# A decoder layer with routed experts: where the token numbers of the last scatters come from, and how many buffers the finished rows have

**Trace summary.** One profiled execution on the slowest core, in us unless ns is written; L12 is line 12 of the kernel. 1 busy time (PEld: TensorE's weight loads), 2 busy tenths in 40 slices (PEclk: granted clock), 3 DMA queues, 4 the chain that ended last, 5 costly groups with the idle time before them and its releaser, 6 DMA issues.

```text
span 1182.1 us, 30682 instructions
## 1 busy us (share of the span) xinstructions
PE 917.4 (78%) x11050; PEld 818.4 (69%) x11051; DVE 829.6 (70%) x2501; ACT 713.6 (60%) x1192; POOL 427.4 (36%) x519
## 2 busy tenths in 40 slices
PE   3888888888669999999999999720005999999991
PEld 2677776777548878888888888510005999999991
DVE  3587878778748888888888888484003777777772
ACT  3666667566358766777666775420003788888881
POOL 3142423323310110000100000513772777777774
PEclk9898889889879999999999999555557999999996
DMA  5930000000010000000010000000112322322310
GB/s 161 210 67 19 18 9 18 9 18 18 1 23 13 12 17 18 12 11 11 11 22 11 0 1 1 1 0 25 53 55 61 71 70 59 74 65 61 72 43 0
DMA packets 91569, 41.98 MB, mean 36 GB/s; under 512 B 46146, under 2 KB 87372, under 8 KB 91524
## 3 DMA queue, kind: packets, MB, share of 16 engines
q1 hardware_dynamic: 86532, 32.83, 13.0%
q0 software_dynamic: 4992, 8.54, 2.3%
HBM read 20.57 MB, written 16.57 MB: 31 GB/s over the span
## 4 chain that ended last, share of the span: by engine, by line
PE 47%; DVE 22%; ACT 13%; issue 9%; POOL 6%; DMA 0%; DVEq 0%; POOLq 0%; ACTq 0%; SPq 0%
PE psum L446 8%; PE psum L448 7%; PE psum L447 7%; PE psum L693 7%; PE psum L548 5%; POOL xd L401 5%; DVE at L955 4%; ACT XTa L766 4%; DVE X L1032 3%; PE psum L699 3%; PE psum L534 3%; ACT qz L766 3%; DVE mx L939 3%; PE psum L525 2%; DVE st L1022 2%
## 5 line engine op out<-in xcount | busy, mean ns | idle before, releaser
L446 PE MATMUL psum<-XTa,qz 128*128 128x128 f16 x768 | 146.2, 226 | 38.1 <-ACT XTa L766 38.1
L955 DVE TENSOR_TENSOR at<-psum,rc 64x32 f32<-64x32 f32 (+1 forms) x768 | 153.5, 200 | 14.4
L780 ACT ACTIVATE pr<-psum 128x512 f32<-128x512 f32 x192 | 114.1, 594 | 78.7 <-PE psum L525 77.6
L939 DVE TENSOR_REDUCE mx<-psum 128x8 bf16<-128x512 f32 x192 | 132.9, 692 | 29.2 <-PE psum L448 23.6
L784 ACT ACTIVATE pt<-psum 128x512 f32<-128x512 f32 x192 | 113.3, 590 | 61.5 <-PE psum L534 61.1
L448 PE MATMUL psum<-XTa,qz 128*128 128x128 f16 x768 | 146.7, 227 | 0.0
L447 PE MATMUL psum<-XTa,qz 128*128 128x128 f16 x768 | 146.7, 227 | 0.0
L446 PE MATMUL psum<-cth,W 128*128 128x128 f16 x384 | 68.6, 222 | 85.5 <-DMA cth<-xd 85.5
L1122 DVE TENSOR_TENSOR qkl<-pr,qkh 128x1024 f16<-128x1024 f32 x46 | 56.8, 1235 | 111.1 <-ACT pr L857 111.1
L856 ACT ACTIVATE qkh<-psum 128x1024 f16<-128x1024 f32 x46 | 47.1, 1023 | 140.1 <-PE psum L448 140.1
L345 POOL CAST mbf<-mraw 128x512 bf16<-128x512 uint8 x16 | 9.8, 613 | 322.7 <-PE psum L448 322.7
(11 more groups left out here) (198 smaller groups left out, 2936.3 us busy)
## 6 DMA issues: line engine op xcount, KB each, us to landing
xd<-blank SPq DMA_DIRECT2D x1, 6072.0 KB, 36.9
X<-xd SPq DMA_DIRECT2D x23, 264.0 KB, 3.0
X<-x_dram SPq DMA_DIRECT2D x16, 256.0 KB, 2.8
wst<-w_dram SPq DMA_DIRECT2D x16, 256.0 KB, 2.7
cin<-ctx_in_dram SPq DMA_DIRECT2D x16, 256.0 KB, 2.9
out_dram<-X,dest POOLq DMA_INDIRECT x92, 2.4
mraw<-mask_dram SPq DMA_DIRECT2D x32, 32.0 KB, 2.6
xd<-XTa,pos POOLq DMA_INDIRECT x64, 2.3
```

The source lines that it names most:

```text
L446: nc.tensor.matmul(out_, lh, rh, start=start, stop=False, **kw)
L780: nc.scalar.activation(pr[u % 2][:], SC[u % 2][:], ACT.Exp).then_inc(s["ex"], 1)
L939: nc.vector.tensor_reduce(mx[u % 2][:], SC[u % 2][:].rearrange("p (r k) -> p r k", k=S), AX.X, ALU.max).then_inc(s["mx"], 1)
L955: m = nc.vector.tensor_tensor(dst, src, r, ALU.mult)
```

**Timings so far.**

- time, median of 3: 1183.73 us
- profiled execution: its own time: 1184.67 us
- profiled execution: span: 1182.1 us
- TensorE (PE) busy: 917.4 us, 78% of the span
- VectorE (DVE) busy: 829.6 us, 70%
- ScalarE (ACT) busy: 713.6 us, 60%
- GpSimd (POOL) busy: 427.4 us, 36%
- output scatters (POOL L425): 92, 94.8 us
- share of the 16 DMA engines, software queue: 2.3%

**Task.**

```python
x = _layernorm(x + self_attention(x))            # 8 heads, blocks of 64 tokens
x = _layernorm(x + cross_attention(x, ctx, mask))  # 16 heads
x = _layernorm(x + ffn(x))

def ffn(x):                                      # x: 128 x 64 x 128, that is 8192 tokens of 128
    logits = jnp.einsum('btd,ed->bte', x, Wr)    # 8 experts
    probs = jax.nn.softmax(logits, axis=-1)
    topk_vals, topk_idx = jax.lax.top_k(probs, 2)
    router_weights = topk_vals / topk_vals.sum(-1, keepdims=True)
    gate = jnp.einsum('btk,btke->bte', router_weights, jax.nn.one_hot(topk_idx, 8))
    h = jax.nn.silu(jnp.einsum('btd,efd->btef', x, W1))   # 512 wide
    y = jnp.einsum('btef,edf->bted', h, W2)
    return jnp.einsum('bte,bted->btd', gate, y)
```

**Patch.** The finished rows get eight buffers in place of four, by parity of the turn, each with a semaphore of its own. `dest` exists twice, and SyncE loads the token numbers from `xd` straight into it, for turn j + 1 after the scatters of turn j - 1 have landed. Both copies on GpSimd, `held` and their semaphores are gone, and so is GpSimd's wait for the scatters of the turn before.

```diff
-        zo = [Xw[:, 2 * GTOK + n * D:2 * GTOK + (n + 1) * D] for n in range(4)]
+        zo = [[Xw[:, 8 * GTOK + (4 * i + n) * D:8 * GTOK + (4 * i + n + 1) * D] for n in range(4)] for i in range(2)]
-        row_token = [v.bitcast(U32).rearrange("p (t c) -> p t c", c=RW)[:, :, D + 2] for v in row]
-        held = sb("held", [P, 2, 4], U32)
-        dest = sb("dest", [P, 4], U32)
+        dest = [sb(f"dest{i}", [P, 4, 2], I32) for i in range(2)]
...
-        put = [sem(f"put{n}") for n in range(4)]
+        ld_i = [sem(f"ld_i{n}") for n in range(2)]
+        put = [[sem(f"put{i}{n}") for n in range(4)] for i in range(2)]
...
+            def load_places(j, i):
+                sp.dma_start(dest[i][:], xd_r[bass.ds(j, 1), :, :, D + 2:RW].rearrange("o p t c -> p (o t) c")).then_inc(ld_i[i], 16)
+
             def turn(j, i):
                 for m in range(2):
                     wait_apart(sp, f_h, 4 * j + 2 * m + 2, ld_w, 96)
                     load(2 * j + m + 4, 2 * i + m)
                 wait_apart(sp, f_z, 4 * j + 4, ld_w, 96)
-                wait_apart(sp, f_id, j + 1, ld_w, 96)
+                wait_apart(sp, f_xs, j + 1, ld_w, 96)
                 load_rows(j + 2, i)
+                if not first_group(j):
+                    again(j, i)
+
+            def again(j, i):
+                for k in range(4):
+                    wait_apart(sp, put[1 - i][k], 8 * (j + i), ld_w, 96)
+                load_places(j + 1, 1 - i)
...
             load_rows(1, 1)
+            for i in range(2):
+                load_places(i, i)
             turn(0, 0)
...
+            again(NJ - 2, 1)
...
                 nc.gpsimd.tensor_tensor(xa[i], row16[i][:, :, 0:D], row16[i][:, :, D:2 * D], ALU.add).then_inc(f_xs, 1)
-                nc.gpsimd.tensor_copy(held[:, i, :], row_token[i]).then_inc(f_id, 1)
...
                 nc.gpsimd.tensor_tensor(nmr[:], mneg[:], rstd[:], ALU.mult).then_inc(f_nm, 1)
-                if not first_group(j):
-                    for k in range(4):
-                        wait_apart(pool, put[k], 16 * j, pool_ready, POOL_READY)
-                wait_apart(pool, f_id, j + 1, pool_ready, POOL_READY)
-                nc.gpsimd.tensor_copy(dest[:], held[:, i, :]).then_inc(f_go, 1)
-                wait_apart(pool, f_go, j + 1, pool_ready, POOL_READY)
                 if more:
                     take(j + 2, i)
+                wait_apart(pool, ld_i[i], 8 * (j - i) + 16, pool_ready, POOL_READY)
                 for k in range(4):
...
-                    nc.gpsimd.indirect_dma_start(out=out_rows, out_offset=bass.IndirectOffsetOnAxis(ap=dest[:, k:k + 1], axis=0), in_=zo[k],
-                                                 in_offset=None, bounds_check=TOK - 1, oob_is_err=False).then_inc(put[k], 16)
+                    nc.gpsimd.indirect_dma_start(out=out_rows, out_offset=bass.IndirectOffsetOnAxis(ap=dest[i][:, k, 0:1].bitcast(U32), axis=0), in_=zo[i][k],
+                                                 in_offset=None, bounds_check=TOK - 1, oob_is_err=False).then_inc(put[i][k], 16)
...
-                    if not first_group(j):
-                        act.wait_ge(put[k], 16 * j)
-                    m = nc.scalar.activation(zo[k], zr[half][:, k, :], ACT.Identity, bias=nmr[:, k:k + 1], scale=rstd[:, k:k + 1])
+                    if not (isinstance(j, int) and j < 2):
+                        act.wait_ge(put[half][k], 8 * (j - half))
+                    m = nc.scalar.activation(zo[half][k], zr[half][:, k, :], ACT.Identity, bias=nmr[:, k:k + 1], scale=rstd[:, k:k + 1])
```

More of the change, by code:

```diff
@@ L211, in program @@
         sent = [sem(f"sent{n}") for n in range(NT // SEG)]
-        f_h, f_si, f_s, f_sl, f_y, f_xs, f_id, f_a, f_z, f_st, f_ag, f_mv, f_rs, f_nm, f_fin, f_go = (sem(n) for n in (
-            "f_h f_si f_s f_sl f_y f_xs f_id f_a f_z f_st f_ag f_mv f_rs f_nm f_fin f_go".split()))
+        f_h, f_si, f_s, f_sl, f_y, f_xs, f_a, f_z, f_st, f_ag, f_mv, f_rs, f_nm, f_fin = (sem(n) for n in (
+            "f_h f_si f_s f_sl f_y f_xs f_a f_z f_st f_ag f_mv f_rs f_nm f_fin".split()))
         ld_t = [sem(f"ld_t{n}") for n in range(4)]
         ld_r = [sem(f"ld_r{n}") for n in range(2)]
-        put = [sem(f"put{n}") for n in range(4)]
+        ld_i = [sem(f"ld_i{n}") for n in range(2)]
+        put = [[sem(f"put{i}{n}") for n in range(4)] for i in range(2)]
         xd_v = xd.bitcast(F16).rearrange("(n r) c -> n r c", r=2 * P)
@@ L424, in give @@
                         wait_apart(pool, f_fin, 2 * j + k // 2 + 2, pool_ready, POOL_READY)
-                    nc.gpsimd.indirect_dma_start(out=out_rows, out_offset=bass.IndirectOffsetOnAxis(ap=dest[:, k:k + 1], axis=0), in_=zo[k],
-                                                 in_offset=None, bounds_check=TOK - 1, oob_is_err=False).then_inc(put[k], 16)
-            nc.gpsimd.memset(dest[:], 0).then_inc(f_fin, 1)
+                    nc.gpsimd.indirect_dma_start(out=out_rows, out_offset=bass.IndirectOffsetOnAxis(ap=dest[i][:, k, 0:1].bitcast(U32), axis=0), in_=zo[i][k],
+                                                 in_offset=None, bounds_check=TOK - 1, oob_is_err=False).then_inc(put[i][k], 16)
+            nc.gpsimd.memset(nmr[:], 0.0).then_inc(f_fin, 1)
             take(0, 0)
@@ L436, in _ @@
             give(NJ - 1, 0, False)
-            for k in range(4):
-                pool.wait_ge(put[k], 16 * NJ)
+            for i in range(2):
+                for k in range(4):
+                    pool.wait_ge(put[i][k], 16 * ((NJ + 1 - i) // 2))
         @block.tensor
```

**Estimate beforehand.** TensorE was taken to set the pace in the last stage, so only the last 39 us could give time back: 1183.7 less 0.5 us gave 1183.2 us, 8 times in 10 between 1181.8 and 1185.4.

**After the run.** Run time went up by 0.78%.

The changed kernel takes 1191.28 us (median of 10 runs, 1184.8 to 1194.77), the kernel before 1181.02 us in as many runs beside it (1177.96 to 1186.14). The ratio formed from all these runs is 1.0078, with a 95% interval of 1.0056 to 1.0100: it is slower by about 9 us (the two medians lie 10.3 us apart). The profiled execution has a span of 1189.9 us, 7.8 us more than before; it had reached GpSimd's first add inside a turn of the last stage 1.2 us sooner (920.50 in place of 921.70).

The account below looks back on a forecast made before the run.

Parts of the forecast that it names:

- idle time won on an engine that already waits: Last stage: TensorE sets the pace, so whatever GpSimd saves per turn of about 11 us only adds to its waiting.
- SyncE's new load and its wait vanish in slack: Last stage, each turn: SyncE's wait and load delay a transpose needed about 19 us later, numbers about 15 us; no cost.
- The way to the other side: Last stage: SyncE, waiting for scatters, delays transpose or rows 0.3 us in 22 turns, 1190 us; slower by over 0.3%: 0.05.
- The tail gives back about 0.5 us: Next to last turn: without the copy of numbers the scatter begins about 0.5 us sooner, and the last turn follows.

**Why the prediction was wrong.**

The change is slower by about 9 us (ratio 1.0078, 1.0056 to 1.0100), where no measurable difference was predicted, with 1183.2 us and a range that ended at 1185.4 us. Main cause: the copy and the waits that were taken out of GpSimd's turn had kept GpSimd's add of rows (128 x 512) behind the start of a subtraction of VectorE (128 x 1024, both inputs in SBUF). Without them the add starts first and VectorE loses nearly all of the time in which the two overlap: the subtraction of the fourth tile in each turn takes 1.56 to 1.99 us in place of 1.22 us, TensorE waits for its result, and a turn lasts 11.59 us in place of 11.13 us. With a wait that puts the add behind the subtraction, and everything else of the change kept, the kernel took 1182.01 us, ratio 0.9993 (0.9969 to 1.0017). The kernel before, with only the add moved ahead of the copy and the waits, took 1195.49 us, ratio 1.0118 (1.0082 to 1.0153).

- **What GpSimd saves in each turn is only "idle time won on an engine that already waits", and so costs and gives nothing.** This step failed. GpSimd was indeed not the bottleneck (43.57 us busy of 56), and TensorE was (55.26 us). But freeing GpSimd early moved its next instruction in time, and that instruction competes with VectorE, whose result TensorE took up 0.18 us after it was finished (1024.16 to 1024.34) in the kernel before. The trace before had the cost in it: the add of the later turns took about 1.99 us while the subtraction ran, and in the first turn, where the add started 0.33 us ahead, the add took 1.16 us, the subtraction 1.91 us, and TensorE waited for 0.40 us. The same is visible in the one row that was used for the tail, where a copy of 128 x 4 ran for 1.22 us beside a VectorE operation in place of 0.18 us. The prediction read from that row what GpSimd loses, and put at nothing what VectorE would lose in the other order: 0.34 to 0.77 us a turn, of which 0.46 us a turn reached the time.
- **SyncE's new load and its wait vanish in slack.** Right. The load (4 KB) landed in 1.9 us in the median and nobody is shown waiting for it; the transpose behind it came later (5.1 us after the load of rows, 1019.00 to 1024.09, where it was 0.96 us, 1027.78 to 1028.74), and TensorE is not shown waiting for it. With these parts kept and only the add held behind the subtraction there is no loss.
- **The way to the other side: a late transpose or late rows, 0.3 us a turn, 1190 us.** The time came out near that figure by coincidence: no wait of TensorE for a transpose appears in the last stage's turns, and with SyncE's part left as it is and only the add held back the loss is gone.
- **The tail gives back about 0.5 us.** Right. In the next to last turn the first scatter starts 2.02 us after the factors (1163.73 to 1165.75) where it started 2.53 us after them (1155.54 to 1158.07). From the last eight matmuls to the last scatter it is 12.85 us (1165.39 to 1178.24) where it was 13.35 us (1157.20 to 1170.55). That gain is real and is a twentieth of the loss.

The Trainium skill, in "SBUF — State Buffer", section "Who interferes with whom", states the mechanism: a VectorE instruction with two SBUF inputs contends with a GpSimd instruction that reads SBUF, and the port pair that the two engines share is an exclusive lock; "Issue order, not op shape, decides who blocks." The traces here agree, with numbers for both orders: in the kernel before the subtraction led by 0.24 us and the add took 1.99 us in place of 1.16 us; after, the add led by 0.55 us and the subtraction took 1.69 us in place of 1.22 us. The second instruction loses 0.14 us less than the overlap, in every turn measured. The runs show the lock by its effect on the times; that it lies in the ports is the page's statement, and no run here separates them from anything else that the two share.

**What to carry to other kernels.**

Before taking an instruction or a wait off an engine with idle time, look for what will start earlier in its place, and at which neighbour's instruction it will then collide. Here an instruction of GpSimd that lasted longer in the profile than the same shape elsewhere (1.99 against 1.16 us) marked a meeting with VectorE. While GpSimd lost, it was free; once VectorE lost, TensorE waited for the result and nearly the whole overlap went into the turn. If such an order matters, fix it by a semaphore rather than leave it to some tenths of a microsecond of issue time: one wait on the subtraction's semaphore gave all of it back.

**What the runs showed of the hardware.**

- More delay is not steadily better or worse. Where the add starts at once, the changed kernel loses about 9 us against the kernel before (ratio 1.0078). With the add held back by about 0.4 us more it loses 15 us (1.0129), by about 0.65 us some 4 us (1.0038, now one order and now the other), and by about 1.7 us nothing (0.9993), since the loss is largest where the add starts just ahead of the subtraction: 0.98 us for a lead of 0.04 us.
- GpSimd's scatters were stretched too. In the kernel before, the issue of one lasted 0.97 us in the median between 931 and 1143 us, in the kernel after 1.41 us, and up to 1.77 us. The long ones start inside a subtraction of VectorE (the 53 that do, in the kernel after, lasted 1.10 to 1.77 us, and no other more than 1.11), as here:

```profile
1028.22 1.23 DVE L1129 TENSOR_TENSOR qkl<-pr,qkh 128x1024 f16<-128x1024 f32 x1 [0.28 <-ACT pr L864]
...
1028.58 1.71 POOL L431 DMA_INDIRECT out_dram<-X,dest  x1 [0.31 <-issue]
```

  The reverse was not seen: the subtraction at 1019.84 lasted 1.23 us though a scatter had started at 1019.07 and ran until 1020.04. The same section of the Trainium skill ("SBUF — State Buffer", "Who interferes with whom") reports, with a reason that it calls inferred, that a `tensor_tensor` did not stall DMAs issued by GpSimd; for these indirect ones the trace differs, and the measurement decides. These longer scatters cost no time: the kernel with the add behind the subtraction has scatters of up to 2.1 us and loses nothing.
